# Four transformer stages on one Trainium2 core: the expert sends written out, with constant waits and four output buffers

## The chip, the core and the metric

The kernel runs on one core of a Trainium2 chip. Its engines work in parallel, each on its own list of instructions: TensorE (PE in the rows; its weight loads are PEld), VectorE (DVE), ScalarE (ACT), GpSimd (POOL) and SyncE (SP, which only issues DMAs). They wait for each other by semaphores. The metric is the time of one execution in microseconds of device time; shown is the median of several runs.

## What is computed

```python
x = L0_attn_x                                    # 8 sequences of 1024 tokens, 128 wide, fp32
x = x + _L0_attn_ref(_layernorm(x), ...)         # linear attention, 16 heads
x = x + _L0_ffn_ref(_layernorm(x), ...)          # 8 experts, the best 2 of each token, gated by a sigmoid
x = x + _L1_attn_ref(_layernorm(x), ...)         # causal attention with squared scores
x = x + _L1_ffn_ref(_layernorm(x), ...)          # a shared expert and 8 experts, the best 2 of each token
```

In an expert layer each token's row goes through its two best experts only, and the two results are added to it with their weights.

## The kernel before

The four lines above are four stages, one after the other: first attention, first experts, second attention, second experts.

**Sorting rows by expert.** In an attention stage each token gets its two experts and two places in a table `xs` in device memory. GpSimd writes its row there by indirect DMAs ("scatters", 128 rows each, 16 for each of the 8 sequences; `scatter`, L608 in the first attention). The scatters of sequence i wait for its indices, `a0_idx`.

**Jobs.** A job is 256 rows of `xs` that belong to one expert. The first expert stage has 72 jobs in 18 groups of four. The second has 104: 12 natural ones (rows in their natural order through the shared expert, no sends), 72 routed ones, and 20 natural ones at the end. `m` is a job's place in its group (0 to 3), `u = m % 2`. Of the buffers, the rows `XT`, the weights `WT` and the row numbers `spot` exist four times (by m), the results `YT` and everything between twice (by u).

For each job j the engines do this:

- SyncE loads `XT` (`load_rows`, L487) after `aim` of the job four before, and `WT` (`load_weights`, L494) after the finish of the job four before. Both stand in one queue, job after job. Behind the loads of job 11 stand nine DMAs that write pad rows (`pad_routed`, L470 and L472).
- TensorE, in its step j: transposes XT of job j+1 (`flip`, L1386), does the first matmuls of job j (`up`, L1398) and the second of job j-1 (`down`, L1409).
- ScalarE, in the first expert stage: a sigmoid (L672).
- VectorE, in its step j: copies the transposed rows of job j+1 (`columns`, L1050), computes the row numbers of job j, to which its results go (`aim`, L1032), multiplies by the gate (`gate`, L1042, two instructions; first expert stage only), and adds the output bias of job j-1 into YT (`finish`, L1018). Each engine works in order, so what stands behind a waiting instruction waits too.
- GpSimd sends the 256 results by two indirect DMAs of 128 rows to the table `ys`, by the row numbers in `spot` (`send_all`, L620). Each raises the semaphore `st` by 16 when it has landed.

**Waits around the sends.** GpSimd's sends run in a hardware loop over the groups, so that the value waited for is in a register. `wait_apart` does such a wait: it first drains GpSimd (once a group, `settle`), and puts the wait on a small instruction of its own, an addition on one element of a tile `word` (L204). VectorE's finish writes YT only after the send of the job two before has landed:

```python
wait_apart(g, s(f"b{n}_ysb{u}"), use(i, m) + 1, settle=(m == 0))   # GpSimd, ahead of a job's two sends
wait_earlier(v, s(f"b{n}_st{u}"), 32 * sent)                       # VectorE, ahead of finish
```

**Where the stages meet.** All 16 scatters of the last sequence stand on GpSimd ahead of the first send. The first 24 jobs (`EARLY`) are known from the first six sequences and load as soon as those are scattered; the others load when all scatters and pads have landed. At the end of an expert stage SyncE waits for all sends before it loads results from `ys`.

Of the kernel before, what the change touches and what calls it, by code (L numbers as in the profile page):

```python
# [7 lines left out]
P = 128  # L8
# [45 lines left out]
def program(nc, x_in, consts, bias_row, w_attn0, w_attn1, w_gate, w_out0, w_exp0, w_exp1, b_out0, b_out1,  # L54
# [10 lines left out]
    with ExitStack() as ctx:  # L65
# [80 lines left out]
        YT = [sb(f"YT{u}", [P, ROWS // P, D]) for u in range(2)]  # L146
# [35 lines left out]
        for n in range(2):  # L182
            for name in "table pads".split():
                s(f"{name}{n}")
            for name in ("xt cols h sig act y ysb st", "xt cols h act y ysb st")[n].split():
                for u in range(2):
                    s(f"b{n}_{name}{u}")
            for m in range(UNROLL):
                for name in "x w spot".split():
                    s(f"b{n}_{name}{m}")  # L190
        words = [sb(f"word{n}", [1, 128]) for n in range(2)]
        spots = itertools.count(1)
        block_ = ctx.enter_context(nc.Block())


        def wait_apart(eng, signal, value, settle=True):

            if settle:  # L200
                eng.drain()  # L201
            word, n = words[eng is not nc.vector], next(spots)
            eng.wait_ge(signal, value)
            eng.tensor_tensor(word[:, n:n + 1], word[:, 0:1], word[:, 0:1], ALU.add)  # L204
# [233 lines left out]
        def _(sp):  # L438
# [82 lines left out]
            for u in range(2):  # L521
                sp.wait_ge(s(f"b0_st{u}"), 32 * (JOBS[0] // 2))
# [34 lines left out]
            def load_got_pair(p):  # L557

                if p == 0:
                    for u in range(2):  # L560
                        sp.wait_ge(s(f"b1_st{u}"), 32 * (JOBS[0] // 2))
# [33 lines left out]
        def _(g):  # L595
            g.memset(vpad[:, :, :, :].rearrange("p t g c -> p (t g c)"), 0.0)
            g.memset(words[1][:, :], 0.0)
# [6 lines left out]
            def scatter(i):  # L604
                g.wait_ge(s("a0_idx"), i + 1)
                for t in range(T * (i % 2), T * (i % 2) + T):
# [4 lines left out]
            def send_all(n):  # L611

                def send_group(i):
                    if natural(n, i):
                        return
                    for m in range(UNROLL):
                        u = m % 2
                        wait_apart(g, s(f"b{n}_ysb{u}"), use(i, m) + 1, settle=(m == 0))
                        for a_ in range(ROWS // P):
                            g.indirect_dma_start(ys[n], bass.IndirectOffsetOnAxis(spot[m][:, a_:a_ + 1], 0),  # L620
                                                 YT[u][:, a_, :], None, bounds_check=2 * TOKENS - 1,
                                                 oob_is_err=False).then_inc(s(f"b{n}_st{u}"), 16)

                every_group(g, n, send_group)

            for i in range(SEQS):
                scatter(i)
            send_all(0)
# [197 lines left out]
        def _(v):  # L826
# [14 lines left out]
            v.memset(words[0][:, :], 0.0)  # L841
# [913 lines left out]
```

## Time and profile before

| | us |
|---|---|
| median of 3 runs | 1567.71 (1564.3 to 1573.17) |
| the profiled execution | 1575.97 |
| its span, first to last instruction | 1574.2 |
| first attention, about | 0 to 289 |
| first experts, first matmul to last send landed | 289 to 570 |
| second attention, about | 570 to 1148 |
| second experts | 1148 to 1574 |
| busy: PE, DVE, ACT, POOL | 1313.9, 1026.1, 721.1, 702.9 |

The stages follow each other, so a microsecond gained in one is gained in all, and each has to be read by itself. In a row of a timeline the first number is the start, the second the duration; in brackets stands how long the engine was idle before it and what ended that. "issue" means that it waited for nothing that the profile shows. A DMA_INDIRECT on POOL lasts as long as GpSimd works on it, not until it lands.

### The profile page before, as it was taken

What the parts mean: (1) busy time and instruction counts of PE and PEld (TensorE: products, weight loads), DVE (VectorE), ACT (ScalarE), POOL (GpSimd) and SP (SyncE); (2) the same over time, 40 slices, a digit from 0 to 9 for tenths busy, and PEclk for the clock granted to TensorE, in tenths of its full rate; (3) what the DMA queues carried; (4) which work ended last, traced back from release to release, by engine and by line L of the source; (5) the groups of instructions that cost most, each with busy time, mean ns of one, the idle gap of its engine ahead of it and who ended that gap; (6) DMA issues with size and microseconds to landing.
All of it is one profiled execution on the core that took longest, in us unless ns stands there. A gap on an engine that the chain in (4) does not pass through costs nothing.

```text
span 1574.2 us, 40873 instructions
## 1 busy us (share of the span) xinstructions
PE 1313.9 (83%) x13792; PEld 1045.8 (66%) x13792; DVE 1026.1 (65%) x3847; ACT 721.1 (46%) x2207; POOL 702.9 (45%) x760
## 2 busy tenths in 40 slices
PE   4887886659998848898888888888878999999997
PEld 1555554448887725565656655565667999889887
DVE  5888877434554459999999999999742222222268
ACT  1322231112222227777777777777633444444443
POOL 1034554755666532222445444444670555555500
PEclk9999897779999968999999999999988999999999
DMA  4000111345665520011111111111187777777776
GB/s 140 4 29 28 40 40 37 111 142 141 164 161 142 141 59 7 24 26 27 40 44 38 43 40 41 40 40 32 37 219 182 221 230 224 212 216 215 208 198 174
DMA packets 151529, 163.63 MB, mean 104 GB/s; under 512 B 20019, under 2 KB 122299, under 8 KB 151378
## 3 DMA queue, kind: packets, MB, share of 16 engines
q1 hardware_dynamic: 133970, 127.79, 30.1%
q0 software_dynamic: 17408, 33.87, 6.3%
q8 instruction: 90, 1.47, 0.4%
q14 instruction: 61, 0.50, 0.1%
HBM read 116.96 MB, written 46.70 MB: 104 GB/s over the span
## 4 chain that ended last, share of the span: by engine, by line
DVE 37%; issue 25%; POOL 15%; PE 9%; DVEq 7%; POOLq 4%; ACT 2%; DMA 1%; SPq 0%
POOL ys L620 11%; DVE turned L1188 7%; POOLq L201 3%; DVE X L1144 2%; DVE WT L1208 2%; POOL xs L608 2%; PE bank L1355 2%; PE bank L1361 2%; POOL word L204 2%; DVE scaled L1191 2%; DVEq L1278 1%; DVE qk L1180 1%; DVEq L1250 1%; POOL xs L643 1%; DVE bn L1149 1%
## 5 line engine op out<-in xcount | busy, mean ns | idle before, releaser
L1398 PE MATMUL bank<-XC,WT 128*128 128x256 f32 x1408 | 345.6, 389 | 27.1 <-DVE XC L1050 26.9
L620 POOL DMA_INDIRECT ys<-YT,spot x288 | 285.3, 990 | 93.3 <-issue 93.3
L1398 PEld LDWEIGHTS bank<-XC,WT 128*128 128x128 f32 x1408 | 259.5, 194 | 64.1 <-DVE XC L1050 34.7
L1018 DVE TENSOR_TENSOR YT<-bank,BT 128x256 f32<-128x256 f32 x176 | 74.5, 423 | 325.1 <-DMA ys<-YT,spot 214.6
L674 ACT ACTIVATE HT<-bank,WT 128x256 f32<-128x256 f32 x416 | 174.3, 470 | 239.6 <-PE bank L1398 237.1
L635 POOL TENSOR_SCALAR_AFFINE_SELECT score<-score 128x2048 f32<-128x2048 f32 x64 | 129.5, 2024 | 305.7 <-ACT score L759 305.7
L1409 PEld LDWEIGHTS bank<-WT,HT 128*128 128x128 f32 x1664 | 202.0, 192 | 5.3
L608 POOL DMA_INDIRECT xs<-xn,idx x128 | 123.1, 962 | 183.3 <-DVE idx L364 144.8
L1409 PE MATMUL bank<-WT,HT 128*128 128x128 f32 x1664 | 202.4, 275 | 0.0
L672 ACT ACTIVATE SG<-bank,WT 128x256 f32<-128x256 f32 x144 | 60.4, 471 | 214.7 <-PE bank L1398 214.7
L643 POOL DMA_INDIRECT xs<-xn,idx x128 | 132.3, 1034 | 43.8 <-issue 30.8
L759 ACT ACTIVATE score<-bank 128x512 f32<-128x512 f32 x256 | 130.4, 592 | 2.2 <-PE bank L1560 2.2
L1361 PE MATMUL bank<-WA,xnT 128*128 128x384 f32 x256 | 126.3, 577 | 0.0
L1574 PE MATMUL bank<-score,vpad 128*32 128x128 f32 x2048 | 69.2, 276 | 56.9 <-DVE X L1233 56.3
L1188 DVE TENSOR_TENSOR turned<-qk,ropeS 128x128 f32<-128x128 f32 x128 | 110.5, 904 | 0.0
L1386 PE MATMUL bank<-K,XT 128*128 128x128 f32 x352 | 71.5, 286 | 42.8 <-DMA XT<-xs 42.4
L1042 DVE SCALAR_TENSOR_TENSOR HT<-bank,WT,SG 128x256 f32<-128x256 f32 x144 | 62.9, 479 | 58.4 <-ACT SG L672 57.9
L204 POOL TENSOR_TENSOR word<-word 1x1 f32<-1x1 f32 x144 | 26.5, 184 | 161.9 <-DVE YT L1018 89.4
L1574 PEld LDWEIGHTS bank<-score,vpad 128*32 128x32 f32 x2048 | 52.2, 109 | 68.5 <-DVE X L1233 68.1
L1050 DVE COPY XC<-bank 128x256 f32<-128x256 f32 x176 | 73.3, 418 | 25.5 <-PE bank L1386 19.2
L1409 PEld LDWEIGHTS bank<-WA,HT 128*128 128x128 f32 x576 | 76.5, 194 | 6.8 <-DVE HT L1042 2.9
L1409 PE MATMUL bank<-WA,HT 128*128 128x128 f32 x576 | 77.4, 278 | 1.7 <-DVE HT L1042 1.6
(233 smaller groups left out, 2496.7 us busy)
## 6 DMA issues: line engine op xcount, KB each, us to landing
WT<-w_exp SPq DMA_DIRECT2D x88, 514.5 KB, 3.7
XT<-xs SPq DMA_DIRECT2D x144, 130.0 KB, 2.7
WT<-w_exp SPq DMA_DIRECT2D x72, 258.5 KB, 2.8
got<-ys SPq DMA_DIRECT2D x64, 128.0 KB, 2.9
BT<-b_out SPq DMA_DIRECT2D x89, 64.0 KB, 4.1
ys<-YT,spot POOLq DMA_INDIRECT x288
X<-x_in SPq DMA_DIRECT2D x8, 512.0 KB, 4.2
xs<-xn,idx POOLq DMA_INDIRECT x256, 2.4
```

The lines of the kernel that those rows point to most:

```text
L608: g.indirect_dma_start(xs[0], bass.IndirectOffsetOnAxis(idx[:, t, c:c + 1], 0), xn2[:, t, 0:XW], None).then_inc(s(f"a0_scat{i % 2}"), 16)
L620: g.indirect_dma_start(ys[n], bass.IndirectOffsetOnAxis(spot[m][:, a_:a_ + 1], 0), YT[u][:, a_, :], None, bounds_check=2 * TOKENS - 1, oob ...
L635: g.affine_select(out=all_scores, in_=all_scores, compare_op=ALU.is_ge, fill=0.0, base=0, pattern=[[0, H], [1, P]], channel_multiplier=-1)\
L643: g.indirect_dma_start(xs[1], bass.IndirectOffsetOnAxis(idx[:, slot(i, t), c:c + 1], 0), xn2[:, slot(i, t), 0:XW], None).then_inc(s(f"a1_s ...
L674: last_ = a.activation(HT[u][:, cc, :], hp[:, c, :], ACT.Gelu_apprx_tanh, bias=bias)
L759: last = a.activation(score[:, t % 2, g, :, :].rearrange("p h c -> p (h c)"), banks[g][:, :], ACT.Square, scale=1.0 / DH)
L1018: v.tensor_tensor(YT[u][:, :, :], banks[6 + u][:, 0:ROWS].rearrange("p (a d) -> p a d", d=D), bt[:, :].unsqueeze(1).broadcast_to([P, ROWS ...
L1188: v.tensor_tensor(th[:, :, :, c], qh[:, :, :, 1 - c], ropeS[:, t, :].rearrange("p (j c) -> p j c", c=2)[:, :, c] .unsqueeze(1).broadcast_t ...
L1361: return pe.matmul(dst, lhsT, rhs, start=False, stop=True)
L1398: last = pe.matmul(hp[:, c, :], WT[m][:, P * cc:P * (cc + 1)], XC[u], start=True, stop=True)
L1409: last = pe.matmul(banks[6 + u][:, D * a_:D * (a_ + 1)], HT[u][:, c, P * a_:P * (a_ + 1)], rhs, start=(c == 0), stop=(c == chunks - 1))
L1574: last = pe.matmul(banks[6][32 * g:32 * g + 32, 0:P], vpad[:, t, g, 32 * hh:32 * hh + 32], score[:, t % 2, g, hh, :], start=(hh == 0), sto ...
```

## The change

The sends are no longer in a loop: all 72 jobs' sends are written out in each expert stage, each waiting for a constant on the first of its two DMAs. `wait_apart`, its drains and the tile `word` are gone. YT exists four times, with a semaphore `st` of its own for each m, so finish waits for the send of the job four before. As nothing else now keeps `spot` from being overwritten while a send still reads it, `aim` waits for that same send. Of the last sequence's 16 scatters eight stand ahead of the first send, and two more ahead of each of the next four.

```diff
-        YT = [sb(f"YT{u}", [P, ROWS // P, D]) for u in range(2)]
+        YT = [sb(f"YT{m}", [P, ROWS // P, D]) for m in range(UNROLL)]
...
-        def wait_apart(eng, signal, value, settle=True):
-            if settle:
-                eng.drain()
-            word, n = words[eng is not nc.vector], next(spots)
-            eng.wait_ge(signal, value)
-            eng.tensor_tensor(word[:, n:n + 1], word[:, 0:1], word[:, 0:1], ALU.add)
...
-            for u in range(2):
-                sp.wait_ge(s(f"b0_st{u}"), 32 * (JOBS[0] // 2))
+            for m in range(UNROLL):
+                sp.wait_ge(s(f"b0_st{m}"), 32 * (JOBS[0] // UNROLL))
...
-            def scatter(i):
+            def scatter(i, own=range(T)):
                 g.wait_ge(s("a0_idx"), i + 1)
-                for t in range(T * (i % 2), T * (i % 2) + T):
+                for t in own:
+                    t += T * (i % 2)
...
-            def send_all(n):
-                def send_group(i):
-                    if natural(n, i):
-                        return
+            def send_all(n, between=None):
+                for i in range(LEAD[n], LEAD[n] + JOBS[0] // UNROLL):
                     for m in range(UNROLL):
                         u = m % 2
-                        wait_apart(g, s(f"b{n}_ysb{u}"), use(i, m) + 1, settle=(m == 0))
+                        if between is not None:
+                            between(UNROLL * i + m)
+                        g.wait_ge(s(f"b{n}_ysb{u}"), use(i, m) + 1)
                         for a_ in range(ROWS // P):
                             g.indirect_dma_start(ys[n], bass.IndirectOffsetOnAxis(spot[m][:, a_:a_ + 1], 0),
-                                                 YT[u][:, a_, :], None, bounds_check=2 * TOKENS - 1,
-                                                 oob_is_err=False).then_inc(s(f"b{n}_st{u}"), 16)
-                every_group(g, n, send_group)
-            for i in range(SEQS):
+                                                 YT[m][:, a_, :], None, bounds_check=2 * TOKENS - 1,
+                                                 oob_is_err=False).then_inc(s(f"b{n}_st{m}"), 16)
+            for i in range(SEQS - 1):
                 scatter(i)
-            send_all(0)
+            def last_sequence(job):
+                half = T // 2
+                if job <= half:
+                    scatter(SEQS - 1, range(half) if job == 0 else [half + job - 1])
+            send_all(0, last_sequence)
...
-                    sent = min(k - 2 * LEAD[n], JOBS[0] // 2) if isinstance(k, int) else k - 2 * LEAD[n]
-                    wait_earlier(v, s(f"b{n}_st{u}"), 32 * sent)
+                    sent = min(i - LEAD[n], JOBS[0] // UNROLL) if isinstance(i, int) else i - LEAD[n]
+                    wait_earlier(v, s(f"b{n}_st{m}"), 32 * sent)
...
                     v.wait_ge(s(f"b{n}_w{m}"), 16 * (1 + n) * (i + 1))
+                    wait_earlier(v, s(f"b{n}_st{m}"), 32 * (i - LEAD[n]))
```

GpSimd where the first expert stage begins, before: from the scatters of the last sequence on. `ysb` is raised by finish; the ISA row is the drain.

```order
L608 DMA xs0<-xn2,idx 67840x130 [waits a0_idx]
L608 DMA xs0<-xn2,idx 67840x130 x15
L204 ISA
L204 TENSOR_TENSOR word1<-word1 1x1 [waits b0_ysb0]
L620 DMA ys0<-YT0,spot0 16384x128 x2
L204 TENSOR_TENSOR word1<-word1 1x1 [waits b0_ysb1]
L620 DMA ys0<-YT1,spot1 16384x128 x2
L204 TENSOR_TENSOR word1<-word1 1x1 [waits b0_ysb0]
L620 DMA ys0<-YT0,spot2 16384x128 x2
```

The same place in the changed kernel, up to the third job's sends:

```order
L598 DMA xs0<-xn2,idx 67840x130 [waits a0_idx]
L598 DMA xs0<-xn2,idx 67840x130 x7
L610 DMA ys0<-YT0,spot0 16384x128 [waits b0_ysb0]
L610 DMA ys0<-YT0,spot0 16384x128
L598 DMA xs0<-xn2,idx 67840x130 [waits a0_idx]
L598 DMA xs0<-xn2,idx 67840x130
L610 DMA ys0<-YT1,spot1 16384x128 [waits b0_ysb1]
L610 DMA ys0<-YT1,spot1 16384x128
L598 DMA xs0<-xn2,idx 67840x130 [waits a0_idx]
L598 DMA xs0<-xn2,idx 67840x130
L610 DMA ys0<-YT2,spot2 16384x128 [waits b0_ysb0]
L610 DMA ys0<-YT2,spot2 16384x128
```

The first send has moved ahead of eight scatters, the drain and the `word` instructions are gone, and the third job's sends read a buffer of their own.

VectorE inside the loop of the first expert stage, before: one step, from the copy of the next job's rows to finish. `w` is raised by the load of the weights, `sig` by ScalarE, `y` by TensorE's second matmul and `st` by a send that has landed.

```order
L1050 COPY XC0<-bank0 128x256 [waits b0_h0]
L1032 SCALAR_TENSOR_TENSOR spot1<-XT1,WT1 128x2 [waits b0_w1]
L1042 SCALAR_TENSOR_TENSOR HT1<-bank4,WT1,SG1 128x256 [waits b0_y1,b0_sig1]
L1042 SCALAR_TENSOR_TENSOR HT1<-bank4,WT1,SG1 128x256
L246 REGISTER_ALU [waits b0_y0]
L1018 TENSOR_TENSOR YT0<-bank6,BT0 128x256 [waits b0_st0]
```

The same step in the changed kernel:

```order
L1044 COPY XC0<-bank0 128x256 [waits b0_h0]
L1026 SCALAR_TENSOR_TENSOR spot1<-XT1,WT1 128x2 [waits b0_st1,b0_w1]
L1036 SCALAR_TENSOR_TENSOR HT1<-bank4,WT1,SG1 128x256 [waits b0_y1,b0_sig1]
L1036 SCALAR_TENSOR_TENSOR HT1<-bank4,WT1,SG1 128x256
L1011 TENSOR_TENSOR YT0<-bank6,BT0 128x256 [waits b0_st0,b0_y0]
```

The order of the work is the same; `aim` has gained a wait for a send, ahead of the gate, and the wait of finish for `st0` now means the send of the job four before.

## Rows read from the trace of the kernel before

**Rows 1.** Both expert stages: us, busy PE, PEld, DVE, ACT, POOL; PEclk, DMA, GB/s

```profile
358.00:557.00 199.00, 177.33 (x1069) 157.42 (x1068) 102.14 (x297) 49.50 (x118) 125.41 (x174) 1.00 0.55 151
1212.00:1489.00 277.00, 271.15 (x1877) 254.68 (x1876) 66.30 (x218) 120.70 (x288) 152.30 (x212) 1.00 0.74 218
```

**Rows 2.** Longest waits, 340 to 560 us: who, for what; total us, times, longest us

```profile
DVE YT L1018 <- DMA ys<-YT,spot: 52.7, 37, 2.6
POOL word L204 <- issue: 36.9, 16, 3.2
```

**Rows 3.** GpSimd's timeline at a group boundary: start, length, what [idle before]

```profile
390.68 0.98 POOL L620 DMA_INDIRECT ys<-YT,spot  x1 [0.30 <-issue]
...
393.49 0.18 POOL L204 TENSOR_TENSOR word<-word 1x1 f32<-1x1 f32 x1 [1.82 <-issue]
...
394.21 1.00 POOL L620 DMA_INDIRECT ys<-YT,spot  x1 [0.54 <-issue]
...
396.82 1.00 POOL L620 DMA_INDIRECT ys<-YT,spot  x1 [0.16 <-issue]
```

**Rows 4.** TensorE's timeline in the first expert stage

```profile
358.36 1.89 PE L1398 MATMUL bank<-XC,WT 128*128 128x256 f32 x8
...
361.19 1.89 PE L1398 MATMUL bank<-XC,WT 128*128 128x256 f32 x8
...
366.65 0.38 PE L1386 MATMUL bank<-K,XT 128*128 128x128 f32 x2
...
556.30 1.89 PE L1398 MATMUL bank<-XC,WT 128*128 128x256 f32 x8
...
560.04 1.16 PE L1409 MATMUL bank<-WA,HT 128*128 128x128 f32 x8 [0.95 <-DVE HT L1042]
```

**Rows 5.** GpSimd's timeline where the first expert stage starts

```profile
296.51 0.96 POOL L608 DMA_INDIRECT xs<-xn,idx  x1 [1.88 <-issue]
...
314.19 0.96 POOL L608 DMA_INDIRECT xs<-xn,idx  x1 [0.30 <-issue]
...
319.38 0.99 POOL L620 DMA_INDIRECT ys<-YT,spot  x1 [0.30 <-issue]
```

**Rows 6.** VectorE's timeline in the first expert stage

```profile
321.74 0.42 DVE L1018 TENSOR_TENSOR YT<-bank,BT 128x256 f32<-128x256 f32 x1 [14.74 <-DMA ys<-YT,spot]
...
337.82 0.42 DVE L1018 TENSOR_TENSOR YT<-bank,BT 128x256 f32<-128x256 f32 x1
...
361.16 0.88 DVE L1042 SCALAR_TENSOR_TENSOR HT<-bank,WT,SG 128x256 f32<-128x256 f32 x2 [1.67 <-ACT SG L672]
...
361.95 0.41 DVE L1018 TENSOR_TENSOR YT<-bank,BT 128x256 f32<-128x256 f32 x1
```

**Rows 7.** TensorE's timeline in the second expert stage

```profile
1208.30 1.89 PE L1398 MATMUL bank<-XC,WT 128*128 128x256 f32 x8
...
1212.03 1.89 PE L1398 MATMUL bank<-XC,WT 128*128 128x256 f32 x8
...
1501.28 1.89 PE L1398 MATMUL bank<-XC,WT 128*128 128x256 f32 x8
```

**Rows 8.** SyncE's own timeline in the first expert stage

```profile
338.45 0.35 SPq L494 DMA_DIRECT2D WT<-w_exp  x1
...
362.57 0.34 SPq L494 DMA_DIRECT2D WT<-w_exp  x1
...
363.74 0.37 SPq L487 DMA_DIRECT2D XT<-xs  x1
```

**Rows 9.** The page's DMA issues: times issued, KB each, us to landing

```profile
XT<-xs SPq DMA_DIRECT2D x144, 130.0 KB, 2.7
XT<-xs SPq DMA_DIRECT2D x32, 128.0 KB, 4.8
```

**Rows 10.** The chain that ended last, around 568 us

```profile
568.06 2.11 DMA ys<-YT,spot
```

**Rows 11.** The sends' line, 310 to 570 us: ns minimum, median, maximum

```profile
L620 POOL DMA_INDIRECT ys<-YT,spot x144: 982/995/1012, 318.1 to 568.1; - x144
```

More of the change, by code:

```diff
@@ L184, in program @@
                 s(f"{name}{n}")
-            for name in ("xt cols h sig act y ysb st", "xt cols h act y ysb st")[n].split():
+            for name in ("xt cols h sig act y ysb", "xt cols h act y ysb")[n].split():
                 for u in range(2):
@@ L188, in program @@
             for m in range(UNROLL):
+                s(f"b{n}_st{m}")
+            for m in range(UNROLL):
                 for name in "x w spot".split():
                     s(f"b{n}_{name}{m}")
-        words = [sb(f"word{n}", [1, 128]) for n in range(2)]
-        spots = itertools.count(1)
         block_ = ctx.enter_context(nc.Block())
-        def wait_apart(eng, signal, value, settle=True):
-            if settle:
-                eng.drain()
-            word, n = words[eng is not nc.vector], next(spots)
-            eng.wait_ge(signal, value)
-            eng.tensor_tensor(word[:, n:n + 1], word[:, 0:1], word[:, 0:1], ALU.add)
         LAST = (JOBS[0] // UNROLL - 1, JOBS[1] // UNROLL - 1)
@@ L520, in _ @@
                 load_group(i)
-            for u in range(2):
-                sp.wait_ge(s(f"b0_st{u}"), 32 * (JOBS[0] // 2))
+            for m in range(UNROLL):
+                sp.wait_ge(s(f"b0_st{m}"), 32 * (JOBS[0] // UNROLL))
             def body(i):
@@ L559, in load_got_pair @@
                 if p == 0:
-                    for u in range(2):
-                        sp.wait_ge(s(f"b1_st{u}"), 32 * (JOBS[0] // 2))
+                    for m in range(UNROLL):
+                        sp.wait_ge(s(f"b1_st{m}"), 32 * (JOBS[0] // UNROLL))
                 if p >= 8:
@@ L596, in _ @@
             g.memset(vpad[:, :, :, :].rearrange("p t g c -> p (t g c)"), 0.0)
-            g.memset(words[1][:, :], 0.0)
             g.memset(pads[:, :, :], 0.0)
@@ L840, in _ @@
             v.memset(ones3[:, :], 1.0)
-            v.memset(words[0][:, :], 0.0)
             v.memset(eps1[:, :], EPS)
@@ L1014, in finish @@
                     v.wait_ge(s(f"b{n}_y{u}"), k + 1)
-                    sent = min(k - 2 * LEAD[n], JOBS[0] // 2) if isinstance(k, int) else k - 2 * LEAD[n]
-                    wait_earlier(v, s(f"b{n}_st{u}"), 32 * sent)
+                    sent = min(i - LEAD[n], JOBS[0] // UNROLL) if isinstance(i, int) else i - LEAD[n]
+                    wait_earlier(v, s(f"b{n}_st{m}"), 32 * sent)
                     bt = BT[0] if n == 0 else BT[m]
-                    v.tensor_tensor(YT[u][:, :, :], banks[6 + u][:, 0:ROWS].rearrange("p (a d) -> p a d", d=D),
+                    v.tensor_tensor(YT[m][:, :, :], banks[6 + u][:, 0:ROWS].rearrange("p (a d) -> p a d", d=D),
                                     bt[:, :].unsqueeze(1).broadcast_to([P, ROWS // P, D]), ALU.add)\
@@ L1024, in finish @@
                         v.drain()
-                        v.tensor_tensor(rows, rows, YT[u][:, :, :], ALU.add)
+                        v.tensor_tensor(rows, rows, YT[m][:, :, :], ALU.add)
                 def aim(i, m):
```

## The prediction

> **What bounds the kernel now.** I read the busy times by stage first [rows 1]. In the second expert stage TensorE is busy 271 of 277 us. In the first it is busy 177 of 199 us, although the granted clock is 1.00 (the higher level, 2.4 GHz) in both: there something else sets the pace. The list of waits for that stage names it: VectorE's bias add (the instruction that fills YT, "finish" below) waits 52.7 us for the DMAs of earlier sends, and GpSimd itself idles 36.9 us ahead of its little `word` instruction with nothing to wait for [rows 2]. So the sends are late, and not because their data are late.
>
> GpSimd's own timeline shows where its time goes [rows 3]. Inside a group of four jobs a job's two sends take 396.82 - 394.21 = 2.61 us. Between groups the next send starts 394.21 - 390.68 = 3.53 us after the last one, instead of about 1.30 us: the drain and the `word` instruction cost some 2.2 us a group. Undisturbed, GpSimd then needs (4 x 2.61 + 2.2) / 4 = 3.17 us a job. TensorE needs 361.19 - 358.36 = 2.83 us a job where nothing stops it; from job 12 (the 13th, 358.36) to job 71, the last (556.30), it took 197.94 us for 59 jobs, 3.355 us each [rows 4]. GpSimd sets the pace of this stage, with the two YT buffers passing its delays back to VectorE, and from there to the loads that SyncE issues behind the same semaphores.
>
> The stage also starts late. The 16 last scatters start at 296.51, 1.263 us apart (17.68 us for 14 steps to 314.19), and the first send follows only after them; its second half starts at 319.38 [rows 5]. VectorE's third finish is released at 321.74, after 14.74 us of waiting [rows 6].
>
> In the second expert stage the sends hurt less: TensorE's 1212.03 - 1208.30 = 3.73 us a job leave GpSimd more time than its 3.17. Still, from job 12 (1208.30) to job 88 (1501.28) TensorE took 292.98 us for 76 jobs, 3.86 each [rows 7]; some late sends reach it there too, through late loads of XT.
>
> **The change, part by part.**
>
> *Start of the first expert stage.* GpSimd starts at the same 296.51. Eight scatters end at 296.51 + 8 x 1.263 = 306.6; send 0 takes 2.61 to 309.2; then four times two scatters and a send, 5.14 us each, so send 4 is through at 329.8 and its second half starts at 328.4. A send's second half releases VectorE 321.74 - 319.38 = 2.4 us after its start [rows 5, 6]. The new wait in `aim` makes job 8 wait for send 4 on VectorE, where job 8's gate and job 7's finish are queued behind it: it passes at 330.8; the gate takes 0.8 (361.95 - 361.16) and `aim` itself some 0.1, and finish 7 starts at about 331.7, against 337.82 now [rows 6]. Up to there TensorE waits about as long in all, in pieces. Releases elsewhere in the trace take about 1 us longer, so the gain is 5.0 to 6.0 us; I take 5.5. It carries on: the load of job 11's weights waits for finish 7 (338.45), SyncE then issues nine pad DMAs ahead of job 12's XT [rows 8], and that block keeps its length and moves forward with finish 7. By then the backlog of sends is gone.
>
> *The loop of the first expert stage.* Drain, `word` instructions and branch go, 2.2 us of GpSimd per group. What is left is 2.61 us a job, less than TensorE's 2.83. With four YT buffers finish waits for the send of four jobs before, not two. The new wait in `aim` asks for the same send one step sooner; queued behind it are the gate, whose product TensorE's second matmul needs, and the finish. Finish 11 started at 361.95; its own length 0.4, 0.3 to the send (the gap between two DMAs), 1.3 to its second half and 2.4 to the release give 366.4. Finish 14 is due three jobs after finish 11, at 370.4, and the gate of job 15 0.8 ahead of it, at 369.6: 3 us to spare.
>
> What is late next is SyncE's load of XT. From finish 11 (361.95) to the weights' issue (362.57) and the issue of XT 16 (363.74) pass 1.79 us [rows 6, 8]. The flip of XT 13 came three jobs before that of XT 16 (366.65), at about 358.15, and finish 11 3.8 us after it. Three jobs therefore take 5.6 us plus the landing; at 2.83 us a job 2.9 us are left for it. The median landing is 2.7 us, and the flip of XT 16 at 366.65 was not kept waiting [rows 4, 9]. With 2.7 the job stays at 2.83, with 3.2 it is (5.6 + 3.2) / 3 = 2.93. I take 2.90, nearer to the end that assumes loads slower than the median: 59 x (3.355 - 2.90) = 26.8 us (31.0 at 2.83).
>
> *End of that stage.* TensorE's last matmuls end at 560.04 + 1.16 = 561.2 [rows 4], but the last send completes at 568.06 + 2.11 = 570.2 [rows 10], 9.0 us later, since GpSimd is behind. Without the backlog this is finish 0.4, 0.3 to the send, 1.3 to its second half, 2.1 to completion and 0.3 allowed for the signals: 4.4 us. Gain 4.6 us. The second attention starts when it is over and is untouched.
>
> *The second expert stage.* At 3.73 us a job the 292.98 us would be 283.5 [rows 7]. If every late XT goes, 9.5 us are gained; some of the last ones belong to the natural jobs at the end, so 9.0. The natural jobs at both ends send nothing.
>
> *Costed at nothing.* Four semaphore waits for two on SyncE at the stage ends (all must be over either way); the two memsets, hidden by the first attention. The wait of the constant kind rides on the DMA instruction, and the trace of before has no send with one. Bounds: 0 us, since a DMA with a wait is one instruction like one without, and 0.5 us a job, what separates `word` from the send today (394.21 against 393.49 + 0.18). I take 0: the first scatters carry such waits, and scatters are 1.263 us apart [rows 3, 5]. VectorE's added wait instructions are hidden by its idle half (52.7 us of waits alone).
>
> Sum: 5.5 + 26.8 + 4.6 + 9.0 = 45.9 us. The profiled execution took 1575.97 us (span 1574.2), 8.3 above the median of the runs; it would take 1530, and the median 1567.7 - 45.9 = 1522 us.
>
> A rule of the Trainium skill speaks against the middle term (SBUF — State Buffer, section "Who interferes with whom"): a VectorE copy in its two-port mode locks GpSimd out, so that descriptors of GpSimd's DMAs wait. By that rule a denser VectorE would slow the sends, by up to one copy of 0.42 us a job: 3.03 instead of 2.90, 7.7 us less, 1530. The trace does not bear it out: 144 sends took between 982 and 1012 ns [rows 11] with VectorE busy half of the time [rows 1].
>
> **The rivals.**
>
> *GpSimd still paces the stage.* If a waiting send costs the 0.5 us above, it needs 3.11 us a job: 59 x 0.21 = 12.4 us less, 1534. For it speaks that sends were never seen with a wait of their own; against it the scatters.
>
> *The wait moves to XT.* The loads come faster, by a sixth in bytes per us. Landing at 3.5 gives 9.1 / 3 = 3.03 us a job, 7.7 us less, 1530; at the 4.8 us that XT takes in the natural jobs [rows 9] it is 3.47, slower than now in the loop, and the total ends near 1555. Against it: at full pace XT landed within 2.9 [rows 4, 8].
>
> *Slower: the written-out code starves GpSimd.* The straight run of scatters shows one idle gap of 1.88 us in which nothing was waited for [rows 5]. Should such a gap come once a job, GpSimd needs 2.61 + 1.88 = 4.49 us a job, 1.13 above the present 3.355 for 72 jobs and 0.76 above 3.73 for 72 more: 136 us slower, some 1700. It decides from 0.75 us of gaps a job. Against it: one gap in 128 scatters. The Trainium skill (Runtime: NRT & Kernel Launch, section "Instruction fetch mechanics") says that straight code is streamed ahead in blocks and that crossing one is mostly hidden, and by that rule this rival does not happen.
>
> *It doesn't do what it says.* The sends' lateness could be covered by something equally late; then 0 to 5 us go, 1563 to 1568. TensorE's undisturbed jobs in [rows 4] speak against it.
>
> **How the numbers follow.** The forecast has 0.64, GpSimd still pacing 0.11, XT 0.13, the slower case 0.04, no effect 0.04, and 0.04 that more goes than I counted (job at 2.83 and an earlier start: 1517 and less). About 0.5%, 8 us, is what a measurement of this kernel can tell from no change. All cases but two are faster by more: 0.92; same 0.04; slower 0.04. Likeliest value 1522; its own range 1517 to 1529 from the bounds of pace and start. With XT and GpSimd pacing and the spread of runs (1564 to 1573, 4 us to a side) 1512 to 1540.
>
> **What would show it.** After: no `word` rows; sends 1.30 us apart, with GpSimd idle between jobs and waiting for finish; VectorE's wait for sends in the first expert stage near the first eight jobs only; TensorE at 2.83 to 2.95 us a job; job 12's up matmul near 353, the last send complete near 533; the second expert stage without XT waits but the one at the pads. Wrong if finish or `aim` still wait for sends in mid-stage, if sends spread beyond 2.9 us a job, or if TensorE's waits for XT grow to half a microsecond a job.

## The result and the profile after

| | before | after |
|---|---|---|
| median of 4 runs each, us | 1569.01 (1564.3 to 1573.17) | 1533.15 (1532.0 to 1534.67) |
| profiled execution, us | 1575.97 | 1532.38 |
| first attention, to the first `up` | 289.24 | 293.21 |
| first experts: first `up` to `up` of job 12 | 69.12 | 62.21 |
| job 12 to job 71 (59 jobs) | 197.94 | 168.86 |
| job 71 to SyncE's first load of `ys` | 13.94 | 10.85 |
| second attention, to its experts' first `up` | 581.20 | 580.46 |
| second experts, to the end | 422.76 | 415.01 |

The change makes the kernel faster: ratio 0.9744, 95% interval 0.9711 to 0.9777, 36 us in the medians. The lower part of the table are differences between rows of the two profiled executions (TensorE's `up` products, SyncE's load of `ys`); it adds up to 43.6 us, and the first attention, which the change does not touch, took 4.0 us longer in the later one. Line numbers have moved: finish is L1011 now, aim L1026, flip L1380, up L1392, down L1403, sends L610.

What limits the expert stages is read from the windows first. These two run from `up` of job 12 to that of job 71, and over 76 jobs of the second stage (columns as in [rows 1]).

```profile
355.42:524.28 168.86, 168.50 (x1062) 155.37 (x1061) 98.31 (x294) 49.42 (x118) 114.81 (x117) 1.00 0.64 178
1174.00:1457.61 283.61, 283.61 (x1978) 267.93 (x1977) 69.97 (x229) 127.67 (x304) 141.50 (x144) 1.00 0.77 224
```

TensorE is busy in all but 0.4 us of 452 us: it sets the pace of both loops now. The waits in the first expert stage say the same (the list of waits from 340 to 530 us).

```profile
POOL ys L610 <- issue: 50.7, 118, 2.2
POOL ys L610 <- DVE YT L1011: 16.8, 7, 12.0
...
PE bank L1380 <- DMA XT<-xs: 11.0, 2, 10.7
...
DVE spot L1026 <- DMA ys<-YT,spot: 2.5, 5, 0.9
```

VectorE's 52.7 us of waiting for sends and GpSimd's 36.9 us ahead of the `word` instruction [rows 2] are gone. The waits for sends at the start of the stage lie ahead of this list's window (16.7 us in six, 290 to 340 us). The 2.5 us in it all lie between 506 and 521 us, behind a gap of 2.16 us ahead of the second of a job's two DMAs, which itself waits for nothing; what made that gap is not shown.

```profile
503.57 0.98 POOL L610 DMA_INDIRECT ys<-YT,spot  x1 [2.16 <-issue]
...
506.55 0.22 DVE L1026 SCALAR_TENSOR_TENSOR spot<-XT,WT 128x2 int32<-128x2 f32 x1 [0.89 <-DMA ys<-YT,spot]
```

Of TensorE's long waits one remains, 10.7 us at the pads.

GpSimd's timeline across a boundary of two groups, between the second half of job 11's send and the first half of job 12's:

```profile
361.49 0.98 POOL L610 DMA_INDIRECT ys<-YT,spot  x1 [0.30 <-issue]
363.05 0.98 POOL L610 DMA_INDIRECT ys<-YT,spot  x1 [0.57 <-issue]
364.33 0.98 POOL L610 DMA_INDIRECT ys<-YT,spot  x1 [0.30 <-issue]
365.88 0.98 POOL L610 DMA_INDIRECT ys<-YT,spot  x1 [0.57 <-issue]
```

A job's two sends are 1.28 us apart, and the next job's follow 1.55 us later, within a group as between groups, where [rows 3] show 3.53. That is 2.84 us a job, TensorE's pace, and GpSimd, which can do two sends in 2.58, stands idle for 0.26 us in each.

TensorE at the `up` products of jobs 12, 13 and 71 and at the last `down` (as [rows 4]):

```profile
355.42 1.89 PE L1392 MATMUL bank<-XC,WT 128*128 128x256 f32 x8
...
358.26 1.89 PE L1392 MATMUL bank<-XC,WT 128*128 128x256 f32 x8
...
524.28 1.89 PE L1392 MATMUL bank<-XC,WT 128*128 128x256 f32 x8
...
528.01 1.16 PE L1403 MATMUL bank<-WA,HT 128*128 128x128 f32 x8 [0.95 <-DVE HT L1036]
```

168.86 / 59 = 2.862 us a job against 3.355.

The start of the stage, GpSimd (as [rows 5]): the scatter behind the long gap, the first send, and the second half of job 4's send.

```profile
300.35 0.97 POOL L598 DMA_INDIRECT xs<-xn,idx  x1 [1.89 <-issue]
...
309.19 1.00 POOL L610 DMA_INDIRECT ys<-YT,spot  x1 [0.30 <-issue]
...
331.01 0.99 POOL L610 DMA_INDIRECT ys<-YT,spot  x1 [0.30 <-issue]
```

VectorE there (as [rows 6]): aim of job 8, released by that send, and finish 7 behind it.

```profile
334.17 0.22 DVE L1026 SCALAR_TENSOR_TENSOR spot<-XT,WT 128x2 int32<-128x2 f32 x1 [3.75 <-DMA ys<-YT,spot]
335.09 0.41 DVE L1011 TENSOR_TENSOR YT<-bank,BT 128x256 f32<-128x256 f32 x1
```

Finish 7 now starts 34.74 us after that scatter (335.09 - 300.35), before 41.31 us [rows 5, 6]. Then SyncE (as [rows 8]): the weights of job 11, the nine pad writes, and the rows of job 12.

```profile
335.71 0.34 SPq L484 DMA_DIRECT2D WT<-w_exp  x1
336.90 8.44 SPq L460 DMA_DIRECT2D xs<-pads  x8
345.38 0.49 SPq L462 DMA_DIRECT2D xs<-pads  x1
346.82 0.40 SPq L477 DMA_DIRECT2D XT<-xs  x1
```

The second expert stage, TensorE (as [rows 7]): `up` of job 12, and of job 88. 283.62 / 76 = 3.732 us a job against 3.855, and no wait for XT between them (before ten, 7.07 us in all).

```profile
1173.99 1.89 PE L1392 MATMUL bank<-XC,WT 128*128 128x256 f32 x8
...
1457.61 1.89 PE L1392 MATMUL bank<-XC,WT 128*128 128x256 f32 x8
```

### The profile page after: what moved, and what is told of

The parts are those of the page before. It is cut to its first block, busy times and chain, and to the rows that moved or that the text cites. A ratio compares the mean times of both kernels' runs of the same rounds, so it can differ in the third digit from the quotient of the medians.

```text
span 1530.6 us, 40658 instructions
## 1 busy us (share of the span) xinstructions
PE 1309.3 (86%) x13792; PEld 1048.0 (68%) x13792; DVE 1022.0 (67%) x3846; ACT 722.9 (47%) x2207; POOL 675.0 (44%) x615
## 4 chain that ended last, share of the span: by engine, by line
PE 43%; DVE 37%; DVEq 7%; issue 6%; POOL 3%; ACT 2%; DMA 2%; SPq 1%; POOLq 0%
PE bank L1392 17%; PE bank L1403 13%; DVE turned L1182 7%; DVE X L1138 2%; PE bank L1380 2%; DVE WT L1202 2%; PE bank L1355 2%; POOL xs L598 2%; PE bank L1349 2%; DVE scaled L1185 1%; DVE X L1105 1%; DVEq L1244 1%; DVE qk L1174 1%; DVEq L1272 1%; DVE WT L1213 1%
## 5 line engine op out<-in xcount | busy, mean ns | idle before, releaser
L610 POOL DMA_INDIRECT ys<-YT,spot x288 | 283.1, 983 | 237.8 <-DVE YT L1011 159.7
L1392 PE MATMUL bank<-XC,WT 128*128 128x256 f32 x1408 | 341.8, 386 | 5.9 <-DVE XC L1044 5.6
L1392 PEld LDWEIGHTS bank<-XC,WT 128*128 128x128 f32 x1408 | 258.1, 193 | 38.9 <-DVE XC L1044 10.1
L1011 DVE TENSOR_TENSOR YT<-bank,BT 128x256 f32<-128x256 f32 x176 | 73.9, 420 | 243.3 <-PE bank L1403 242.9
L1403 PEld LDWEIGHTS bank<-WT,HT 128*128 128x128 f32 x1664 | 202.1, 192 | 5.4
L1403 PE MATMUL bank<-WT,HT 128*128 128x128 f32 x1664 | 202.4, 275 | 0.0
L1380 PE MATMUL bank<-K,XT 128*128 128x128 f32 x352 | 69.7, 281 | 24.9 <-DMA XT<-xs 24.5
L1403 PEld LDWEIGHTS bank<-WA,HT 128*128 128x128 f32 x576 | 75.5, 193 | 15.9 <-DVE HT L1036 10.1
L1403 PE MATMUL bank<-WA,HT 128*128 128x128 f32 x576 | 77.3, 277 | 9.4 <-DVE HT L1036 9.4
L1554 PE MATMUL bank<-queriesT,keysT 32*128 32x512 f32 x512 | 75.3, 658 | 0.4
```

The costliest lines, as they stand in the source:

```text
L1380: last = pe.transpose(banks[u][:, P * a_:P * (a_ + 1)], XT[m][:, a_, 1:D + 1], ident)
L1392: last = pe.matmul(hp[:, c, :], WT[m][:, P * cc:P * (cc + 1)], XC[u], start=True, stop=True)
L1403: last = pe.matmul(banks[6 + u][:, D * a_:D * (a_ + 1)], HT[u][:, c, P * a_:P * (a_ + 1)], rhs, start=(c == 0), stop=(c == chunks - 1))
```

## The experiments

The theory after the result: what held the first expert stage was the drain on GpSimd, once in four jobs; with it gone TensorE is the limit. The rivals: the four output buffers brought the gain, or the spread of the scatters did, or the writing out. This table gives each profile by the stages of the first table (us; the loop's pace per job behind it), the runs' median, and the median of the kernel before in the runs shared with it. Kernels with the same number in the last column shared those runs and the chip.

| kernel | att. 1 | start | loop (a job) | end | att. 2 | exp. 2 | median (range) | before |
|---|---|---|---|---|---|---|---|---|
| before | 289.2 | 69.1 | 197.9 (3.355) | 13.9 | 581.2 | 422.8 | | |
| after | 293.2 | 62.2 | 168.9 (2.862) | 10.9 | 580.5 | 415.0 | 1533.2 (1532.0-1534.7) | 1569.0 |
| before_again | 298.0 | 69.7 | 189.2 (3.206) | 13.1 | 580.4 | 426.1 | 1575.5 (1568.6-1578.2) | 1574.3 |
| two_buffers | 295.2 | 63.1 | 170.2 (2.885) | 11.2 | 580.4 | 416.7 | 1538.8 (1536.8-1539.4) | 1574.3 |
| all_ahead | 293.3 | 62.8 | 168.6 (2.858) | 10.8 | 580.5 | 417.1 | 1535.6 (1534.2-1536.8) | 1574.3 |
| drain_back | 296.8 | 68.5 | 191.0 (3.237) | 13.7 | 580.1 | 415.5 | 1565.6 (1563.1-1568.2) | 1574.3 |
| four_in_loop | 294.7 | 67.2 | 193.4 (3.278) | 13.8 | 581.0 | 412.8 | 1565.9 (1558.8-1566.9) | 1567.4 |
| drain_twice | 295.5 | 68.6 | 190.6 (3.230) | 14.6 | 582.1 | 412.2 | 1562.6 (1559.0-1565.4) | 1567.4 |
| pads_spread | 294.2 | 52.6 | 170.6 (2.892) | 10.8 | 580.4 | 415.2 | 1525.0 (1523.6-1525.6) | 1567.4 |
| pads_thin | 295.8 | 44.3 | 177.3 (3.005) | 11.5 | 580.9 | 414.9 | 1523.0 (1518.7-1526.5) | 1567.4 |
| pads_late | 292.3 | 53.0 | 173.0 (2.931) | 10.8 | 580.6 | 411.3 | 1522.9 (1521.3-1532.1) | 1572.2 |
| pads_late_thin | 295.1 | 45.6 | 175.5 (2.974) | 11.5 | 580.1 | 414.8 | 1522.5 (1520.8-1524.8) | 1572.2 |
| after_again | 297.7 | 62.0 | 168.6 (2.857) | 10.8 | 580.0 | 415.4 | 1536.5 (1533.6-1537.4) | 1572.2 |

**drain_back: the drain alone.** The changed kernel with one line more ahead of each group's first send:

```diff
+                        if m == 0:
+                            g.drain()
                         g.wait_ge(s(f"b{n}_ysb{u}"), use(i, m) + 1)
```

> The changed kernel with one drain on GpSimd ahead of the first send of each group of four jobs, in both expert stages; no words, constant waits, four buffers. Theory: a group then takes GpSimd 8 x 1.3 + 2.2 to 2.7 = 12.6 to 13.1 us against 11.4 on TensorE, 0.29 to 0.41 us a job in 60 jobs: 1548 to 1560 us, GpSimd without a wait for the finish in the first expert stage, and little in the second (3.7 us a job there). Rival (the written-out code and the four buffers brought the gain, the drain hides): 1532 to 1537.

It took 1565.6 us, ratio to before 0.9941 (0.9921 to 0.9962): of the change's 36 us all but some 9 are back, and these are about what the second expert stage kept (415.5 us against 422.8 and 426.1). The first expert stage is the old one: start 68.5, loop 3.237 us a job, end 13.7. Written-out sends, constant waits, four buffers and spread scatters together leave it where it was, at 273.1 us between the two profiles of the kernel before (281.0 and 272.0). GpSimd's timeline between two groups:

```profile
436.77 0.98 POOL L612 DMA_INDIRECT ys<-YT,spot  x1 [0.30 <-issue]
440.83 0.98 POOL L612 DMA_INDIRECT ys<-YT,spot  x1 [3.07 <-issue]
442.11 0.98 POOL L612 DMA_INDIRECT ys<-YT,spot  x1 [0.30 <-issue]
```

440.83 - 436.77 = 4.06 us where two sends follow each other in 1.29: the drain costs 2.8 us here (gaps of 3.9 to 4.5 in the undisturbed part of the stage), more than I had expected, and all other steps of a group are 1.28 to 1.30, so GpSimd hardly ever waits for a finish. With the drain VectorE meets the sends again, now in aim (its list of waits, 370 to 560 us):

```profile
DVE spot L1028 <- DMA ys<-YT,spot: 74.5, 51, 3.7
```

My expectation, 1548 to 1560, was short by over 5 us. It had left out the start, where three drains stand among the first sends (68.5 instead of 62.2), and the end of the stage (13.7 instead of 10.9).

**drain_twice: what the drain waits for.** The same with a second `g.drain()` behind the first.

> The changed kernel with two drains in a row ahead of the first send of each group of four jobs; one of them alone gave 1565.6 us and 3.2 us a job in the first expert stage. Theory A (a drain waits until the sends under way are out, so the second finds nothing to wait for): within 4 us of that, 1563 to 1570, and the gap between groups stays at 4.0 to 4.4 us. Theory B (each drain has a price of its own, 2.7 to 3.1 us): the gap grows to some 7 us, 17 gaps of the first stage add 46 to 53 us, and the second stage becomes slower too (10.3 + 6 us a group against 14.9 on TensorE): 1615 to 1650.

Theory A holds: 1562.6 us, 3.230 us a job, and the gaps are as with one drain (3.9 to 4.4). One of them:

```profile
435.41 0.98 POOL L613 DMA_INDIRECT ys<-YT,spot  x1 [0.31 <-issue]
439.32 0.98 POOL L613 DMA_INDIRECT ys<-YT,spot  x1 [2.93 <-issue]
```

The second drain is nearly free (its record lasts 0.07 us), so the first one's price is a wait, not work. It waits for the landing of the last send. The `aim` of the job four later waits for the same landing, so VectorE's rows show when it came, here and at the boundary of drain_back above:

```profile
438.19 0.22 DVE L1029 SCALAR_TENSOR_TENSOR spot<-XT,WT 128x2 int32<-128x2 f32 x1 [0.57 <-DMA ys<-YT,spot]
```

```profile
439.77 0.22 DVE L1028 SCALAR_TENSOR_TENSOR spot<-XT,WT 128x2 int32<-128x2 f32 x1 [1.14 <-DMA ys<-YT,spot]
```

The last send of the group releases VectorE 2.78 us after its start here (435.41 to 438.19) and 3.00 us in drain_back (436.77 to 439.77); the next send starts 1.13 and 1.06 us behind that. The traces also hold the drain itself and every raise of the semaphores, and they say the same in all five profiles with a drain: at the 168 boundaries where the drain stands directly behind a send, it ends 0.36 to 0.37 us after that send's last raise, whether the send took 2.10 or 4.63 us to land. So a boundary takes the landing plus some 1.2 us, and the price differs from kernel to kernel as the landing does: 2.1 to 2.4 us in the faster groups of the kernel before, 2.6 to 3.2 in drain_back. The Trainium skill (Perfetto Trace Analysis, section "DMA Instruction — SWDGE (GPSIMD)") says that such an instruction's end in a profile is the end of making descriptors and not of moving data; the rows agree, 0.98 us long with releases at 2.78 and 3.00.

**two_buffers: the buffers alone taken away.** The changed kernel with `YT` and its semaphore by u:

```diff
-        YT = [sb(f"YT{m}", [P, ROWS // P, D]) for m in range(UNROLL)]
+        YT = [sb(f"YT{u}", [P, ROWS // P, D]) for u in range(2)]
...
-                    sent = min(i - LEAD[n], JOBS[0] // UNROLL) if isinstance(i, int) else i - LEAD[n]
-                    wait_earlier(v, s(f"b{n}_st{m}"), 32 * sent)
+                    sent = min(k - 2 * LEAD[n], JOBS[0] // 2) if isinstance(k, int) else k - 2 * LEAD[n]
+                    wait_earlier(v, s(f"b{n}_st{u}"), 32 * sent)
...
-                    wait_earlier(v, s(f"b{n}_st{m}"), 32 * (i - LEAD[n]))
```

> The changed kernel with two output buffers and two send semaphores again; sends written out, no drain, last scatters spread. Theory (the drain and the words on GpSimd were the pace): a job's two sends and their landing take 1.3 + 1.0 + 2.1 to 3.5 us, 4.4 to 5.8 us behind its finish, about two jobs of TensorE at 2.86 (5.7), so two buffers nearly do: 0 to 0.2 us a job, 1533 to 1545 us, most of it in the jobs 0 to 8 of the first expert stage, where scatters lie between sends. Rival (the buffers brought the gain): VectorE waits for the sends as before, 3.2 us a job or more, 1553 us or above.

1538.8 us, ratio 0.9771 (0.9744 to 0.9798): without the drain two buffers nearly do. The loop is 0.023 us a job slower, 1.4 us in 59 jobs, the start 0.9 (the theory had put most of the loss there); most of the gain stays.

**four_in_loop: the buffers alone added** to the kernel before (the same edit the other way round, with the wait in aim; loop, drain and words kept).

> The kernel before with the four output buffers and four send semaphores alone: sends in the loop, with drain and words, all scatters ahead. Theory (the drain paces the first expert stage, and in the second either edit is enough): the first expert stage stays at 272 to 281 us, the second comes from 423 to 426 us down to 415 to 418, 1562 to 1569 us, 6 to 10 us under the runs of the kernel before. Rival (the buffers bring most of the gain): first expert stage under 255 us, below 1550.

1565.9 us, ratio 0.9976 (0.9944 to 1.0008): no difference that counts, and not the 6 to 10 us expected. The first expert stage stays at 274.4 us (67.2 + 193.4 + 13.8). In the second the loop from job 12 to job 88 takes 283.8 us, as in the changed kernel, with no wait for XT; it took 293.0 and 291.5 in the two profiles of the kernel before, 284.3 with two buffers and no drain, 284.2 with four buffers and the drain. So by the profiles it takes both there, two buffers and a drain, to make sends late enough for TensorE, and either edit removes it. Why the medians show only 1.5 us of that is open: the kernel before was not profiled on this chip.

**all_ahead: the spread of the scatters alone taken back.**

```diff
-                half = T // 2
-                if job <= half:
-                    scatter(SEQS - 1, range(half) if job == 0 else [half + job - 1])
+                if job == 0:
+                    scatter(SEQS - 1)
```

> The changed kernel with all 16 scatters of the last sequence ahead of job 0's sends, as before the change. Theory: the sends start 8 x 1.3 = 10.4 us later, GpSimd catches up partly, and the 6.9 us that job 12's up product gained against the first up product goes back: 1537 to 1542 us, and nothing else moves. Rival: the 10.7 us in which TensorE waits for job 12's rows behind the pad writes covers it all: 1532 to 1535.

1535.6 us; the first expert stage is 242.3 us against 241.9, the start 62.8 against 62.2. Theory missed, the rival's number came, and its reason was not the right one either. GpSimd's timeline: send 0 comes 10.4 us later, but send 4's second half where it was.

```profile
319.60 1.00 POOL L610 DMA_INDIRECT ys<-YT,spot  x1 [0.30 <-issue]
...
331.23 0.98 POOL L610 DMA_INDIRECT ys<-YT,spot  x1 [0.30 <-DVE YT L1010]
```

Job 8 waits for send 4, and ahead of its end stand 16 scatters and 5 x 2 sends in either order: 331.23 here, 331.01 in the changed kernel, in stages that began 0.1 us apart. VectorE waits once for 10.65 us (and twice for less than 1.6) instead of five times for up to 3.75; behind that its finish 7 starts 1.3 us later than in the changed kernel (336.42 against 335.09), of which 0.7 us are left at job 12.

**before_again: the same kernel, profiled a second time.**

> The kernel before, unchanged, profiled a second time. Its first profiled execution took 1576 us by the profile's own time and the median of its runs is 1569, so the stages of that one trace are some 7 us too long together. Theory: the first expert stage, from the first up product to the restart of the loads of the second attention, takes 281 us again (279 to 283), and the difference lies in the granted clock of the attention stages, so the first up product comes at 285 to 293 us. Rival: the spread sits in the GpSimd chain, and the first expert stage takes 274 us or less in an execution near the median.

The rival's number came: 272.0 us for the first expert stage, where the first profile had 281.0. But the first attention, 298.0 us against 289.2, differs as much the other way, beyond what the theory allowed. The gaps between GpSimd's groups show where the 9 us lay. In the first profile six in a row, from 468 us on, are 4.55 to 4.94 us, as this one (GpSimd, kernel before):

```profile
511.42 0.98 POOL L620 DMA_INDIRECT ys<-YT,spot  x1 [0.30 <-issue]
515.41 0.18 POOL L204 TENSOR_TENSOR word<-word 1x1 f32<-1x1 f32 x1 [3.00 <-issue]
516.13 1.00 POOL L620 DMA_INDIRECT ys<-YT,spot  x1 [0.54 <-issue]
```

and a group takes 13.9 to 14.7 us instead of the 12.8 to 13.2 that go with the gap of [rows 3]. In the second profile the same gaps are 3.36 to 3.52:

```profile
438.73 0.98 POOL L620 DMA_INDIRECT ys<-YT,spot  x1 [0.30 <-issue]
441.46 0.18 POOL L204 TENSOR_TENSOR word<-word 1x1 f32<-1x1 f32 x1 [1.75 <-issue]
442.18 1.00 POOL L620 DMA_INDIRECT ys<-YT,spot  x1 [0.54 <-issue]
```

So the loop of the kernel before has two paces, some 12.9 and 14.4 us a group, and changes between them in mid-stage. They go with two landing times, by the records named under drain_twice: the last send of a group took 2.1 to 2.4 us to land at the faster pace and 3.3 to 3.7 in the six slow groups.

**after_again, pads_late, pads_late_thin, pads_spread, pads_thin: what is left.** The one long wait of TensorE in each expert stage of the changed kernel stands behind SyncE's row of nine pad writes. These kernels issue them one by one behind the loads:

```diff
-            def pad_routed(n):
+            def pad_routed(n, e):
...
-                load_group(i)
-                if i == 2:
-                    pad_routed(0)
+                load_group(i, lambda job: pad_routed(0, job - 11) if job >= 11 else None)
...
-                if i == 1:
-                    pad_routed(1)
+                    if UNROLL * i + m >= 4:
+                        pad_routed(1, UNROLL * i + m - 4)
+            pad_routed(1, E)
```

> The changed kernel with the nine pad writes of each expert stage issued one behind each job's loads (jobs 11 to 19 of the first stage, jobs 4 to 11 and one more behind them in the second), instead of nine in a row on SyncE ahead of the loads of jobs 12 (first stage) and 8 (second). Theory (the one long wait that is left, 10.7 and 10.5 us of TensorE on XT, is SyncE's row of nine pad writes): the second stage gains 8 to 10.5 us; the first gains 3 to 10, since the sends are behind there and TensorE meets them next; 1513 to 1523 us. Rival (the loads themselves are slow there, with the pad traffic beside them): 1530 to 1535.

1525.0 us, ratio 0.9723 (0.9672 to 0.9773), 8 us below the changed kernel's median on another chip, and above the 1513 to 1523 that the theory gave. The first stage gained 7.8 us (241.9 to 234.1), as expected; the second gained nothing (415.0 to 415.2). Of its 10.5 us on XT 7.9 came back as three shorter waits (TensorE, flips of jobs 5, 8 and 12):

```profile
1127.83 0.69 PE L1382 MATMUL bank<-K,XT 128*128 128x128 f32 x2 [3.52 <-DMA XT<-xs]
...
1142.35 0.44 PE L1382 MATMUL bank<-K,XT 128*128 128x128 f32 x2 [1.28 <-DMA XT<-xs]
...
1160.60 0.44 PE L1382 MATMUL bank<-K,XT 128*128 128x128 f32 x2 [3.10 <-DMA XT<-xs]
```

> As the run with the pads spread, and the last 16 scatters one ahead of each of the jobs 0 to 15, instead of eight ahead of job 0 and two ahead of each of the jobs 1 to 4. Theory: with the pad row gone GpSimd's backlog of scatters is what TensorE meets in jobs 4 to 11; spread thinner it costs 3.9 us a job there instead of 5.2, and job 12's up product comes 2 to 7 us earlier than with the pads spread alone: 1508 to 1519 us. Rival (the order of scatters and sends doesn't matter, since as many stand ahead of the sends that TensorE waits for): no difference over 1.5 us to the run with the pads spread.

```diff
-                if job <= half:
-                    scatter(SEQS - 1, range(half) if job == 0 else [half + job - 1])
+                if job < 2 * T:
+                    scatter(SEQS - 1, [job // 2], [job % 2])
```

1523.0 us, its range across that of pads_spread: the theory's 1508 to 1519 was missed, and the medians differ by 1.9 us, a little over the rival's 1.5. Job 12's `up` did come 8.3 us earlier (44.3 against 52.6), more than the theory's 2 to 7, and the loop gave 6.7 of it back (177.3 against 170.6): the ten jobs from job 12 on took 37.7 us against 30.9, and VectorE's `aim` waited for sends up to 379 us. Whatever the order, TensorE meets the 16 scatters until GpSimd has made up for them.

The second stage's pads later, two behind each of jobs 6 to 9:

```diff
-                    if UNROLL * i + m >= 4:
-                        pad_routed(1, UNROLL * i + m - 4)
-            pad_routed(1, E)
+                    job = UNROLL * i + m
+                    for e in (2 * job - 12, 2 * job - 11):
+                        if job >= 6:
+                            pad_routed(1, e)
```

> As the run with the pads spread, but in the second expert stage two pad writes behind each of the natural jobs 6 to 9 and the last behind job 10. With one from job 4 on, SyncE stood until 1124.4 us for the table that the pads need, TensorE waited 3.5 us for job 5's rows, and 3.1 us ahead of job 12 for the last pad to land. Theory (these two waits gave back what the row of pads had cost): both go, the first up product of job 12 comes 4 to 7 us nearer to that of job 0, and the time is 1517 to 1521 us. Rival (a pad beside the loads costs TensorE what it cost in the row): 1523 to 1526.

1522.9 us, between what the two expected. Job 12's `up` of the second stage came 53.7 us after the first instead of 57.6, just short of the 4 to 7; waits of 3.1, 0.3, 0.9 and 1.2 us on XT remain around the pads.

> As the run before it, with one scatter ahead of each of the jobs 0 to 15. Theory (GpSimd has the same work ahead of the point where it catches up, so the order doesn't matter): within 2 us of the run before it. Rival: 2 to 5 us faster, as its pads_spread counterpart's median was 1.9 us lower.

1522.5 us, ratio 0.9668 (0.9627 to 0.9708), the lowest median of all and 0.4 us from pads_late: the order of the scatters doesn't matter here either. But its second expert stage, with the same edit as pads_late, took 414.8 us and not 411.3, job 12's `up` came 57.2 us after the first and not 53.7, and the waits on XT around the pads are 2.6, 2.8, 1.4 and 2.9 us. A gain from the later pads is therefore not shown.

> The changed kernel, unchanged, on the same chip as the two above. Theory (TensorE paces both expert stages now, so that its runs scatter only with the attention stages): 1531 to 1536 us, the first expert stage 241 to 243 us from the first up product to the restart of the loads of the second attention, while that of the kernel before came as 281 and as 272. Rival (the first stage still has two paces): over 246 us in this profile, or runs over 1540.

1536.5 us (1533.6 to 1537.4), 0.5 above the theory's upper end, and 241.4 us for the first expert stage, as the theory said. On this chip the two last kernels with the pads moved are 14 us below it. In the profiles some 9 of these lie in the two expert stages (656.8 us together against 648.0 and 647.4), most of the others in the first attention, which no edit touches.

## Why the prediction was right or wrong

The time came as 1533 us where 1522 was forecast: inside the wide range, outside the likeliest case's own (1517 to 1529). The mechanism was the one described, and no rival took place; the step that failed is the last, from the sum to the median, and with it the size of the loop term.

- **The sum** was 45.9 us. Against the same profiled execution the stages it speaks of gave 6.91 + 29.08 + 3.09 + 7.75 = 46.8.
- **From the sum to the median: wrong.** "It would take 1530, and the median 1567.7 - 45.9 = 1522" subtracts a gain measured on one execution from the median of others. That execution was 8.3 us above the median, and six slow groups, some 9 us, stood in the very loop that the change removes (before_again: 272.0 us for the stage instead of 281.0). The prediction's own working could have told: it reckoned GpSimd at 3.17 us a job and read 3.355, and took the 0.185 us between them, 10.9 us in 59 jobs, into the gain without a reason; before_again ran at 3.206. That the 8.3 us are those same groups is argued, not shown: before_again took longer still (1578.2 us) with the loop fast, as its first attention was 8.7 us longer. Against before_again the stages of the changed kernel gave 41.1 us instead of 46.8; the 5 us between that and the medians' 36 stay open, since single times don't show stages. The first half of the sentence, 1530 for a profiled execution, was 2.4 us off (1532.4): the first attention's 4.0 us, less 1.7 us that the other stages gave above the sum. In the medians the gain is 36 us, twice (1569.0 to 1533.2, 1572.2 to 1536.5).
- **Start of the first expert stage**, 5.5 (5.0 to 6.0): 6.91, above its bounds. The working was close, by two errors against each other: send 4's second half, 31.9 us behind the row at the gap, came at 30.7, since that row is the second scatter of the sequence and the prediction took it for the first; its release took 3.16 us (331.01 to 334.17) and not 2.4; finish 7, at 35.2, came at 34.7. But the text told the gain by the order of the scatters; all_ahead shows 0.6 us from it, drain_back 6.3 from the drains among the first sends.
- **The loop**, 26.8 at 2.90 us a job: 29.08 at 2.862 in the first pair of profiles; against before_again it is 20.3. TensorE was the floor, as argued, and XT landed in 2.5 us in the median, so that the allowance for late loads (2.90 instead of 2.83) was mostly not needed. The price of the drain, 2.2 us a group, came from one boundary; in the six slow groups it was 3.3 to 3.6, and in drain_back, where GpSimd does nothing but send, 2.6 to 3.2.
- **End of the stage**, 4.6: 3.09. The mis-sized part is the queue ahead of the last send. TensorE ends its last jobs closer together (`up` to `up` 2.62 us, and the last `down` 2.00 behind the one before it), so that the sends of jobs 70 and 71 follow each other without a pause, and job 71's starts at 531.64, 2.0 us behind the end of its finish (529.21 + 0.42) where 0.3 was reckoned.
- **The second expert stage**, 9.0: 7.75. From job 12 to job 88 it gave 9.36, as said; the natural jobs ahead of job 12 took 1.5 us longer, in a part that the change doesn't touch (55.6 to 61.7 us over the nine profiles of kernels with the pads in a row).
- **Costed at nothing**: right. A send that carries its own wait starts 1.28 to 1.30 us after the one before when its data are there. The `word` instruction itself was nearly free, too: 1.32 us from send to send across it.
- **The rivals.** GpSimd pacing: it steps from job to job in 1.55 us where it can do 1.29. XT: no wait over 0.4 us after the pads. Starving: two unexplained gaps of 2.16 us in 288 sends (503.57 us, and one in the second expert stage at 1394.77), both ahead of a second DMA that waits for nothing. The prediction's 3.03 us a job by the rule of the Trainium skill (SBUF — State Buffer, section "Who interferes with whom") did not come: the 144 sends of the stage took 980 to 996 ns with VectorE at 98 of 169 us, so this trace shows no such contention. It doesn't test the rule for copies between tiles in SBUF, as all of VectorE's copies there read a bank of PSUM, where TensorE's products land (`XC<-bank`).

What stays open: why the last send of a group lands after 2.2 us in one stretch and after 3.4 in another, what makes the gaps of 2.16 us, and why the first attention took 289 to 298 us among 13 profiles, though no kernel changes it. The runs of the kernel before scatter widely (1566.2 to 1592.1 in 15), those of the kernel after little (1533.6 to 1537.4 in 6 on another chip), and those with the drain and four buffers lie between (5 to 8 us from lowest to highest in 6 to 10). The two paces would fit that, but single executions without a profile don't show their stages.

## What to carry to other kernels

A drain on GpSimd was here a wait for the sends under way: its price was their way to memory, and it came on top of the engine's own work as often as the drain did. Look for such a wait where an engine that issues DMAs idles with nothing to wait for. The order of the issues hardly mattered here, as the same number stood ahead of the one that was waited for: count them up to that point before calling a spread a gain. A gain summed up on one profiled execution belongs to that execution; before it is taken from a median, look whether the part that goes ran there as slowly as its own working says, or slower.

## What the runs showed of the hardware

A drain on GpSimd directly behind an indirect DMA ended 0.36 to 0.37 us after that DMA had landed, at all of 168 boundaries in five profiles, with landings of 2.10 to 4.63 us. A second drain right behind the first took 0.07 us (gaps of 3.9 to 4.5 us between groups with one and 3.9 to 4.4 with two).

The nine pad writes of 256 rows each hold SyncE's queue, and everything behind them, for 8.9 us (336.90 to 345.87). The eight whose row number is first loaded into a register follow each other in 1.15 us on the average (336.90 to 344.96), of which the DMA's own record takes 0.37 to 0.41; the rest goes mostly to loading and checking the number.
